# Sums of dt*A in an SSD block: one fp32 matmul, or two fp16 matmuls of a high and a low part

### What is the reference?

```python
def _ssd(xh, dt, A, Bm, Cm):
    xdt = xh * dt[..., None]
    dA = dt * A
    ...                                              # split into chunks of tokens
    Acs = jnp.cumsum(dAc, axis=2)
    Lmat = jnp.exp(_segsum(dAc.transpose(0, 1, 3, 2)))   # exp of sums over segments s+1..t
    Y_diag = jnp.einsum('bcln,bcsn,bchls,bcshp->bclhp', Cc, Bc, Lmat, xc)
    decay_st = jnp.exp(Acs[:, :, -1:, :] - Acs)
    states = jnp.einsum('bcln,bclh,bclhp->bchpn', Bc, decay_st, xc)
    chunk_decay = jnp.exp(Acs[:, :, -1])
    ...                                              # scan of the states over the chunks
    Y_off = jnp.einsum('bcln,bchpn,bclh->bclhp', Cc, prev, jnp.exp(Acs))
    return (Y_diag + Y_off).reshape(b, l, h, p)

def _mamba3(x, in_proj, conv_w, conv_b, A_log, dt_bias, D, norm_w, out_proj):
    ...                                              # projection, causal convolution of 4 taps, silu
    y = _ssd(xh, dt, A, Bm, Cm) + xh * D[None, None, :, None]
    yg = y.reshape(b, l, D_INNER) * jax.nn.silu(z)
    yn = yg * jax.lax.rsqrt(jnp.mean(yg * yg, -1, keepdims=True) + EPS) * norm_w
    return yn @ out_proj
```

### What was edited?

dt*A, held at -60,000 or above, is split once before the loop into a high part, rounded to fp16, and a low part, the rest. GpSimd spreads both parts into fp16 operands, so `da_upto` and `da_wide` are made twice; TensorE multiplies each part with an fp16 copy of the triangular matrix and adds the two in PSUM. The number of records on TensorE stays: two of 512 columns and four of 128 columns a chunk. The per-tile copy of the scalars carries five fields instead of four.

```diff
@@ build_ssd @@
-    DT, DA, LEFT, DCH = range(4)
+    DT, HIGH, LOW, LEFT, DCH = range(5)
+    FIELDS = 5
+    DEEP = -60000.0
...
+        after_half = part.sb("after_half", [CH, CH], F16)
+        upto_half = part.sb("upto_half", [CH, CH], F16)
...
@@ before the loop, VectorE @@
-                    nc.vector.tensor_copy(scalars[:, :, DA, :], da[:]).then_inc(dt_step, 1)
+                    nc.vector.tensor_scalar(high[:], da[:], DEEP, None, ALU.max).then_inc(dt_step, 1)
+                    dve.wait_ge(made, 10)
+                    nc.vector.tensor_copy(after_half[:], after[:]).then_inc(dt_step, 1)
+                    nc.vector.tensor_copy(upto_half[:], upto[:]).then_inc(dt_step, 1)
+                    dve.wait_ge(dt_step, 7)
+                    nc.vector.tensor_copy(scalars[:, :, HIGH, :], high[:]).then_inc(dt_step, 1)
+                    nc.vector.scalar_tensor_tensor(out=scalars[:, :, LOW, :], in0=da[:], scalar=DEEP, in1=high[:],
+                                                   op0=ALU.max, op1=ALU.subtract).then_inc(dt_step, 1)
...
-        da_upto = [part.sb(f"da_upto{u}", [CH, HEADS, CH]) for u in range(SUBS)]
+        da_upto = [part.sb(f"da_upto{u}", [CH, 2, HEADS, CH], F16) for u in range(SUBS)]
...
-        da_wide = [part.sb(f"da_wide{k}", [CH, SUBS, HEADS, NS]) for k in range(2)]
+        da_wide = [part.sb(f"da_wide{k}", [CH, 2, SUBS, HEADS, NS], F16) for k in range(2)]
...
@@ decays, TensorE @@
                     for p in range(HALVES):
-                        pair = da_wide[k][:, sub(u), 2 * p:2 * p + 2, :].rearrange("s h n -> s (h n)")
-                        last = nc.tensor.matmul(fade_ps[:, p, :], pair, upto[:], start=True, stop=True)
+                        for part16 in range(2):
+                            pair = da_wide[k][:, part16, sub(u), 2 * p:2 * p + 2, :].rearrange("s h n -> s (h n)")
+                            last = nc.tensor.matmul(fade_ps[:, p, :], pair, upto_half[:], start=(part16 == 0),
+                                                    stop=(part16 == 1))
                     last.then_inc(fade_done, 1)
                     pe.wait_ge(mix_done, LEAD + c)
-                    pe.wait_ge(da_upto_done, LEAD + c + 1)
-                    nc.tensor.matmul(seg_ps[:].rearrange("s h t -> s (h t)"), after[:],
-                                     da_upto[u][:].rearrange("j h t -> j (h t)"), start=True, stop=True
-                                     ).then_inc(seg_done, 1)
+                    pe.wait_ge(da_upto_done, LEAD + 2 * (c + 1))
+                    for part16 in range(2):
+                        last = nc.tensor.matmul(seg_ps[:].rearrange("s h t -> s (h t)"), after_half[:],
+                                                da_upto[u][:, part16].rearrange("j h t -> j (h t)"),
+                                                start=(part16 == 0), stop=(part16 == 1))
+                    last.then_inc(seg_done, 1)
...
@@ segments, GpSimd @@
-                    nc.gpsimd.tensor_tensor(da_upto[u][:], upto[:].unsqueeze(1).to_broadcast(wide),
-                                            now[k][:, sub(u), DA, :].unsqueeze(2).to_broadcast(wide), ALU.mult
-                                            ).then_inc(da_upto_done, 1)
-                    if u == 0:
-                        nc.gpsimd.tensor_copy(da_wide[k][:], now[k][:, :, DA, :].unsqueeze(3).to_broadcast(
-                            [CH, SUBS, HEADS, NS])).then_inc(da_wide_done, 1)
+                    for part16, field in enumerate((HIGH, LOW)):
+                        nc.gpsimd.tensor_tensor(da_upto[u][:, part16], upto[:].unsqueeze(1).to_broadcast(wide),
+                                                now[k][:, sub(u), field, :].unsqueeze(2).to_broadcast(wide), ALU.mult
+                                                ).then_inc(da_upto_done, 1)
+                        if u == 0:
+                            nc.gpsimd.tensor_copy(da_wide[k][:, part16], now[k][:, :, field, :].unsqueeze(3).to_broadcast(
+                                [CH, SUBS, HEADS, NS])).then_inc(da_wide_done, 1)
```

More of the change, by code:

```diff
@@ L1990, in build_ssd @@
         upto = part.sb("upto", [CH, CH])
-        scalars = part.sb("scalars", [CH, NT * SUBS, 4, HEADS])
+        after_half = part.sb("after_half", [CH, CH], F16)
+        upto_half = part.sb("upto_half", [CH, CH], F16)
+        scalars = part.sb("scalars", [CH, NT * SUBS, FIELDS, HEADS])
         keep = part.sb("keep", [CH, NT])
@@ L2014, in build_ssd @@
             da = pre.sb("da", [CH, NT * SUBS, HEADS])
+            high = pre.sb("high", [CH, NT * SUBS, HEADS], F16)
             almost_one = pre.sb("almost_one", [CH, 1])
@@ L2133, in _ @@
                     dve.wait_ge(da_done, 1)
-                    nc.vector.tensor_copy(scalars[:, :, DA, :], da[:]).then_inc(dt_step, 1)
+                    nc.vector.tensor_scalar(high[:], da[:], DEEP, None, ALU.max).then_inc(dt_step, 1)
[6 more added lines that the diff above has]
+                                                   op0=ALU.max, op1=ALU.subtract).then_inc(dt_step, 1)
                     dve.wait_ge(sums_exp, 2)
-                    dve.wait_ge(dt_step, 7)
+                    dve.wait_ge(dt_step, 11)
         xh = [part.sb(f"xh{k}", [CH, TILE]) for k in range(2)]
@@ L2145, in build_ssd @@
         gate = [part.sb(f"gate{k}", [CH, HALVES, TILE]) for k in range(2)]
-        now = [part.sb(f"now{k}", [CH, SUBS, 4, HEADS]) for k in range(2)]
-        da_upto = [part.sb(f"da_upto{u}", [CH, HEADS, CH]) for u in range(SUBS)]
+        now = [part.sb(f"now{k}", [CH, SUBS, FIELDS, HEADS]) for k in range(2)]
+        da_upto = [part.sb(f"da_upto{u}", [CH, 2, HEADS, CH], F16) for u in range(SUBS)]
         mix = [part.sb(f"mix{u}", [CH, HEADS, CH]) for u in range(SUBS)]
@@ L2244, in decays @@
                     if u == 0:
-                        pe.wait_ge(da_wide_done, LEAD + t + 1)
+                        pe.wait_ge(da_wide_done, LEAD + 2 * (t + 1))
                     pe.wait_ge(c_exp, LEAD + c)
                     for p in range(HALVES):
-                        pair = da_wide[k][:, sub(u), 2 * p:2 * p + 2, :].rearrange("s h n -> s (h n)")
-                        last = nc.tensor.matmul(fade_ps[:, p, :], pair, upto[:], start=True, stop=True)
+                        for part16 in range(2):
+                            pair = da_wide[k][:, part16, sub(u), 2 * p:2 * p + 2, :].rearrange("s h n -> s (h n)")
+                            last = nc.tensor.matmul(fade_ps[:, p, :], pair, upto_half[:], start=(part16 == 0),
+                                                    stop=(part16 == 1))
                     last.then_inc(fade_done, 1)
                     pe.wait_ge(mix_done, LEAD + c)
-                    pe.wait_ge(da_upto_done, LEAD + c + 1)
-                    nc.tensor.matmul(seg_ps[:].rearrange("s h t -> s (h t)"), after[:],
-                                     da_upto[u][:].rearrange("j h t -> j (h t)"), start=True, stop=True
-                                     ).then_inc(seg_done, 1)
+                    pe.wait_ge(da_upto_done, LEAD + 2 * (c + 1))
[4 more added lines that the diff above has]
+                    last.then_inc(seg_done, 1)
                 def chunk_in(t, k, u, last_tile):
@@ L2571, in take_scalars @@
                                                 "p s f h -> p (s f h)"),
-                                            ones_col[:].to_broadcast([CH, SUBS * 4 * HEADS]), ALU.mult).then_inc(now_done, 1)
+                                            ones_col[:].to_broadcast([CH, SUBS * FIELDS * HEADS]), ALU.mult).then_inc(now_done, 1)
                 def leave(t, k, u):
```

### Where does the old version spend its time?

The page is one execution under the profiler, slowest core; times in us unless marked ns, Lnnn a source line. Parts: engine busy times, 40 slices in busy tenths (PEclk is TensorE's granted clock), DMA queues, the critical chain, the costliest instruction groups (busy, mean ns, idle before and its releaser), DMA issues. The chain is left out here.

```text
span 9542.6 us, 115619 instructions
## 1 busy us (share of the span) xinstructions
PE 7974.4 (84%) x26375; PEld 3720.2 (39%) x26503; DVE 7142.4 (75%) x9882; ACT 4845.6 (51%) x8649; POOL 4965.3 (52%) x3150
## 2 busy tenths in 40 slices
PE   4888888888888888876888999997878887888878
PEld 1333333333333333332333444443454445444435
DVE  3999999999999999984658888883147774677741
ACT  3555555555555555552024555555245553555551
POOL 0888888888888888872750000000025554455520
PEclk7999999999999999998998999998979987899989
DMA  2332333233232223221000000000410001000004
GB/s 83 92 94 93 91 91 92 93 93 94 93 94 94 91 91 93 93 91 32 0 35 18 10 1 10 1 1 3 164 56 9 9 8 41 10 9 8 9 3 176
DMA packets 288111, 540.96 MB, mean 57 GB/s; under 512 B 40235, under 2 KB 41847, under 8 KB 283159
## 3 DMA queue, kind: packets, MB, share of 16 engines
q1 hardware_dynamic: 287766, 537.41, 17.8%
HBM read 490.83 MB, written 46.47 MB: 56 GB/s over the span
## 5 line engine op out<-in xcount | busy, mean ns | idle before, releaser
L1071 POOL TENSOR_TENSOR m_seen<-m_state,m_c_wide 128x1024 f32<-128x1024 f32 x1024 | 2409.0, 2358 | 637.5 <-DVE m_state L984 568.6
L752 PE MATMUL m_y_ps<-m_seen,k_ident 128*128 128x512 f32 x4096 | 2139.9, 647 | 6.0 <-POOL m_seen L1071 2.5
L860 ACT ACTIVATE m_fade_ps<-m_dt,m_decay 128x512 f32<-128x512 f32 x2051 | 1396.0, 688 | 1207.0 <-DVE m_state L984 1206.1
L984 DVE TENSOR_TENSOR_SCAN m_state<-m_fade_ps,m_carried,m_driven 128x512 f32<-128x512 f32 x1536 | 1888.7, 1268 | 101.8 <-ACT m_fade_ps L860 101.8
L752 PEld LDWEIGHTS m_y_ps<-m_seen,k_ident 128*128 128x128 f32 x4096 | 820.5, 205 | 888.5 <-issue 773.5
L1530 ACT ACTIVATE at_weight<-at_score_ps,at_below 128x512 f32<-128x512 f32 x1024 | 703.8, 687 | 643.1 <-PE at_score_ps L1468 522.3
L959 DVE TENSOR_TENSOR m_driven<-m_dtu,m_b_ps 128x1024 f32<-128x1024 f32 x768 | 919.9, 1205 | 60.6 <-POOL m_dtu L1046 60.6
L1555 DVE TENSOR_TENSOR at_w_low<-at_weight,at_w_high 128x512 f16<-128x512 f32 x1024 | 727.7, 711 | 35.2
L741 PE MATMUL m_b_ps<-m_bc,m_pick 128*128 128x512 bf16 x642 | 267.0, 416 | 547.7 <-DVE m_driven L959 545.3
L984 DVE TENSOR_TENSOR_SCAN m_state<-m_fade_ps,m_carried,m_pooled 128x512 f32<-128x512 f32 x512 | 633.4, 1268 | 48.1 <-ACT m_fade_ps L860 45.5
L1063 POOL TENSOR_TENSOR m_pooled<-m_dtu,m_b_copy 128x1024 f32<-128x1024 f32 x256 | 603.0, 2356 | 19.2 <-DMA m_b_copy<-rows_dram 18.8
(11 more groups left out here) (512 smaller groups left out, 15168.6 us busy)
## 6 DMA issues: line engine op xcount, KB each, us to landing
m_c_wide<-rows_dram SPq DMA_DIRECT2D x1027, 256.0 KB, 3.1
m_b_copy<-rows_dram SPq DMA_DIRECT2D x257, 256.0 KB, 4.0
f2x_ring<-in_L_ffn_weight SPq DMA_DIRECT2D x32, 1024.0 KB, 6.1
f3x_ring<-in_L_ffn_weight SPq DMA_DIRECT2D x32, 1024.0 KB, 5.5
normed_dram<-ln_normed SPq DMA_DIRECT2D x97, 256.0 KB, 2.0
m_normed<-normed_dram SPq DMA_DIRECT2D x66, 256.0 KB, 3.4
k_x<-in_x SPq DMA_DIRECT2D x8, 1024.0 KB, 12.1
m_again<-normed_dram SPq DMA_DIRECT2D x32, 256.0 KB, 3.4
```

Source lines behind the costliest of these rows:

```text
L752: nc.tensor.matmul(y_ps[h][:], const.ident[:], seen[:, n % AHEAD, h, :], start=False, stop=(n == NS - 1)).then_inc(y_done, 1)
L860: nc.scalar.activation(fade_ps[k % BANKS][:], dt[v][:, h, :], ACT.Exp, scale=decay[:, h, n:n + 1]).then_inc(fade_done, 1)
L984: nc.vector.tensor_tensor_scan(state[:, n % AHEAD, h, :], fade_ps[(2 * n + h) % BANKS][:], source, carried[v][:, h, n:n + 1], ALU.mult, AL ...
L1071: nc.gpsimd.tensor_tensor(seen[:, n % AHEAD, :, :], state[:, n % AHEAD, :, :], c_wide[:, n % AHEAD, :].unsqueeze(1).to_broadcast([CH, HALV ...
```

### How long did it take before?

| what | before |
|---|---|
| median of three executions | 9,554.56 us (9,553.39 to 9,560.8) |
| profiled execution: its time, span in the profile | 9,544.3 us, 9,542.6 us |
| the two SSD passes | about 7,040 to 9,040 us of the span |
| engines busy in 7,240 to 7,440 us | PE 168.35, DVE 146.61, ACT 115.88, POOL 118.29 of 200 us |
| granted TensorE clock there | 0.89 of full speed |
| one tile (start of `state_ps` of a tile's third chunk to the next) | 7,500.04 to 7,530.67 us: 30.6 us |
| GpSimd's multiply of the faded C (L2603), mean | 943 ns, four a tile |
| VectorE's convolution step (L2467), mean | 1,083 ns, nine a tile |

### What did the forecast say?

It took TensorE, then VectorE, then GpSimd's normalisation to set a tile's pace; -1.3 + 1.5 = +0.2 us a tile, 13 us over 64 tiles, gave 9,567 us, range 9,485 to 9,640.

### What happened to the run time?

Run time went up by 1.8%.

The changed kernel took 9,729.61 us (median of four, 9,727.73 to 9,732.54) against 9,553.97 us before: a ratio of 1.0183, with a 95% interval of 1.0166 to 1.0201. That is slower by 176 us, some 2.7 us for each of the 64 tiles of the two SSD passes (in the trace of the kernel before they lie, with their preparation, at 6,940 to 8,047 and 8,052 to 9,157 us). The forecast was 9,567 us, with a range up to 9,640.

A forecast was written before the change was run, and what follows sets the result against it.

The forecast's parts named there:

- two terms of about 90 us: In the two SSD passes: 1.3 us a tile saved on TensorE against 1.5 us added on VectorE, each worth 90 us.
- Which engines set the pace: In an SSD tile: TensorE the first 13 us, VectorE the next 14 us, then over GpSimd's normalisation back to TensorE.
- The saving of 1.3 us a tile on TensorE: Fade and segment sums get 0.55 to 0.7 us cheaper a chunk; two of four chunks count, about 1.3 us a tile.
- The 1.5 us a tile that VectorE gives back: GpSimd's second operands run beside VectorE's convolutions: 2 to 2.5 us more in the first block, under 1 in the second.
- The price that the forecast used: Beside VectorE's convolution steps, each microsecond of GpSimd work was claimed to cost VectorE about half a microsecond.
- The way to the other side: GpSimd's fp16 writes disturb VectorE little: only 0.4 us a tile given back, 0.9 won, 58 us, near 9,497 us.

### Why was the prediction wrong?

It forecast 9,567 us, as the difference of two terms of about 90 us; the kernel took 9,730 us, 176 us more than before. The main cause is GpSimd's second set of operands: added to the fp32 kernel, where nobody reads it, it took 9,729.4 us, and fp16 on TensorE without it, the low part left out of the sums, took 9,550.4 us, the time of before. It acts in two ways: VectorE's convolutions slow down beside it by more than was forecast, and TensorE, which then waits longer, loses its clock, which the forecast left out. The steps of the prediction one by one:

**Which engines set the pace: right.** It said that in a tile the lead passes from TensorE (output projection to the state of chunk 0) to VectorE (the blocks of convolutions) and over GpSimd's normalisation back. The runs bear this out: TensorE's work behind the convolutions was made faster by unused filler matmuls that raised its clock there, and nothing was won (9,737 us against 9,730).

**The saving of 1.3 us a tile on TensorE: right as work, wrong as time.** The sums of a chunk fell from 1.41 to 0.67 us. In tiles at full clock TensorE's stretch without a pause fell from 12.80 to 11.41 us, so 1.39 us. But the forecast booked it as won, and with fp16 and one set of operands it is given back in two ways. VectorE starts its convolutions earlier, beside GpSimd work that used to lie before them, and they take 0.76 us a tile more for that alone. And TensorE loses clock in more tiles, so that the mean stretch falls by 0.8 us only, from 13.40 to 12.60 us. The time was that of before (ratio 0.9997, 0.9988 to 1.0007).

**The 1.5 us a tile that VectorE gives back: too small, the first step that failed.** The convolution steps took 768.2 us instead of 610.9 us, 157 us or 2.45 us a tile. The price that the forecast used, half a microsecond of VectorE for a microsecond of GpSimd beside it, was about right for the first two blocks of convolutions: they took 2.20 us more (7.77 instead of 5.57) for 3.7 us more of GpSimd. What it mis-sized is the length of that company: 6.4 us instead of 2.8 us in a tile followed in the trace, so 3.7 us more where 2 to 2.5 us more had been forecast. The second set takes 3.0 us there, as GpSimd is slowed as well, and TensorE's saving moves the convolutions into the first set by the rest. With fp32 on TensorE the second set alone made 1.72 us a tile, the saving alone makes 0.76 us; the two add up to 2.48.

That the place of GpSimd's work matters, at the same amount, is shown by moving one of its pieces, the operands of the next tile's chunk 1, behind the normalisation: 9,535 us instead of 9,730 us. VectorE's step `conv = xbc * w + conv` has both tensors in SBUF and took between 739 and 1,754 ns, as GpSimd was quiet or busy; `mix`, with one operand in PSUM, took 673 to 692 ns throughout, also beside GpSimd. The Trainium skill (SBUF — State Buffer, "Who interferes with whom") says that a VectorE instruction with two SBUF inputs contends with a GpSimd instruction that reads SBUF, and that one with at most one, outside its two-port modes, does not; the trace agrees, with these two ranges.

**The clock: missing from the sum, the second step that failed.** With the two terms as measured, -1.39 and +2.5 us a tile, the sum would have come to some 9,625 us (an estimate, their sum times 64 on top of 9,554), still within the range up to 9,640; the clock takes it out. VectorE's delay makes TensorE wait 4.9 us for `mix` of chunk 2 where it waited 1.7 us. It then ran at 0.50 of its clock (1.2 of 2.4 GHz) to the end of the tile and through the output projection. Its stretch took 13.8 us so in nearly every tile, against 11.41 us at full clock; before, 20 of 29 tiles had full clock in it and 9 had not. The wait for `mix` alone does not decide it: with chunk 1's operands moved TensorE waits for `mix` as long, but hardly at all for the state of chunk 1 behind it, and the stretch has full clock in 27 of 29 tiles. With filler matmuls at both of these waits, and the convolutions as slow as ever, the kernel took 9,643 us, 80 to 87 us less, although the filler brought full clock in 12 of 29 tiles only. The Trainium skill (TensorE: Matmul & The Clock Gate, "What's actually happening") calls half rate the default and says that activity lifts it; the trace agrees: 0.50 behind the waits, 1.00 in the same place behind the filler in one of those 12 tiles.

**The sum again**, in measured terms: the stretches that follow each other in a tile, in us, as means of the 29 tiles of the forward pass's trace that have all three blocks. TensorE is busy throughout its stretch in each of these runs, so what a mean has above 12.80 (fp32) or 11.41 (fp16) is lost clock.

| | TensorE's stretch | convolutions, first two blocks | third block | the rest | tile |
|---|---|---|---|---|---|
| before | 13.40 | 5.57 | 4.33 | 7.94 | 31.2 |
| changed | 13.77 | 7.77 | 4.64 | 7.94 | 34.1 |
| fp32, second set that nobody reads | 14.58 | 7.00 | 4.64 | 7.93 | 34.1 |
| fp16, one set | 12.60 | 6.34 | 4.33 | 7.94 | 31.2 |
| changed, chunk 1's operands moved | 11.59 | 7.77 | 3.67 | 7.93 | 31.0 |
| changed, filler at both waits | 12.37 | 7.77 | 4.64 | 7.93 | 32.7 |

The changed kernel loses 2.9 us a tile: -1.39 of TensorE work, +2.51 of convolutions, +1.76 of clock (2.36 instead of 0.60). The 58 such tiles of both passes make about 169 of the 176 us. The rest of a tile, with GpSimd's normalisation in it, stays as it was, so GpSimd's longer work costs nothing by coming late itself. With one set of operands or with two, fp16 takes 0.8 us from the stretch and adds 0.77 us to the convolutions. Why 9 tiles of the kernel before lose clock stays open.

**The way to the other side** that the forecast named, GpSimd's fp16 writes disturbing VectorE little, did not happen. The wide copy takes 1.50 us as a cast to fp16 beside a convolution, as it did in fp32.

### What carries over to other kernels?

A cheaper instruction on one engine was paid for with operands from another here, and the bill came on a third engine: look for the instructions with two SBUF inputs beside which the new GpSimd work will run, and put it beside PSUM reads or waits instead (the same work, one piece of it moved, was worth 194 us, the larger part of it through TensorE's clock). A saving upstream moves the work downstream against what runs beside it, so take the overlap after the saving, not before. And where TensorE will wait longer, cost the work behind the wait at the lower clock too.

### What did the runs show of the hardware that was not expected?

- GpSimd is slowed as well as VectorE: in the changed kernel the multiply that makes `da_upto` takes 1.48 us where a convolution step already runs, and 1.04 us with VectorE on PSUM operands or waiting, or where it starts just before the convolution; the step then takes 1.52 us instead of 0.75. The wide cast takes 1.50 us beside a convolution and 1.04 us at the least.
- TensorE's clock came back late. After the 4.9 us wait it stayed at 0.50 over 13 us in which TensorE worked most of the time, but with further waits of 0.8 and 0.9 us; where a shorter third block of convolutions took the first of these away, the output projection ran at full clock, after the same 4.9 us wait.
